# Key tiles from last to first with reversed queries, row maxima per query tile, the last group of heads in two sweeps, and spectral norms by wide products

## Chip, cores and metric

The kernel runs on all 8 cores of one Trainium2 chip, one launch. The metric is the device time of the slowest core in microseconds. Each core works by itself, on the same program with its own inputs; there is no exchange between cores.

## What is computed

The input is 2 batches of 2048 tokens with 256 features. Four residual stages follow each other, each on a layer-normalised input: causal attention with 16 heads of 16 features, a mixture of 8 experts (2 per token) with a shared expert, a gate, and the same mixture once more. The change touches only the attention:

```python
def sn_dense(x, W, u, sigma_param):
    v = W @ u;    v = v / norm(v)
    u2 = W.T @ v; u2 = u2 / norm(u2)
    sigma = einsum('c,cd,d->', v, W, u2)
    return x @ (sigma_param[0] / sigma * W)
qkv = sn_dense(batch, W_qkv, u_qkv, sigma_qkv)
att = einsum('bhqd,bhkd->bhqk', q, k) * hd ** (-0.5)
att = softmax(where(causal == 0, big_neg, att), axis=-1)
x = einsum('bhqk,bhkd->bhqd', att, v)
x = sn_dense(x, W_proj, u_proj, sigma_proj)
...
x = x + attn_a(layernorm(x)); x = x + ffn(layernorm(x))
x = x + attn_b(layernorm(x)); x = x + ffn(layernorm(x))
```

## The kernel before

**Who works on what.** Four cores share a batch. A core owns every fourth query, 512 of them in 4 query tiles of 128, and sees all 2048 keys in 16 key tiles of 128 (or 4 key chunks of 512). So a key tile is seen by the queries from column 32 j on (j the key tile). Matrices are split into a high and a low part, and three fp32r matmuls make one fp32 product (`three`).

**Prologue.** The tokens come in five blocks, the queries first, then the key chunks 0 to 3. Each is normalised, transposed on TensorE, and projected to keys or queries (`project`) and values (`project_values`). The keys of the first group of heads go straight to the tile `kp`, the rest through DRAM. The spectral norms run beside this: `sig_sums` on ScalarE makes W u (row sums `vr`), TensorE squares and sums them (`norms`), multiplies the scaled vector back through W in 16 narrow matmuls (`back_product`) and sums again (`sigmas`); VectorE and GpSimd do the small steps between. From this comes `exp_scale`, which the first exponential needs.

**Maxima.** Softmax needs each query's maximum first. Per group of 4 heads there are 40 maxima: a matmul of a query tile with a key chunk into one of three PSUM banks (`ring`), and a VectorE reduction into `part`, with a mask where the chunk holds the diagonal. `STREAM` lists them in order, group by group. When all 40 of a group are there, `group_maxima` folds them into `mneg`, a "turn" on TensorE transposes that, ScalarE copies it to `mneg_t`, and a DMA issued by ScalarE writes it as an extra row of the queries `qp`. A step of the next group may start when that row has landed. The first 49 items of the stream (`PROLOGUE`) stand ahead of the first step; 20 of them are mixed with the projections (`EARLY`), the rest are handed out to the steps by `stream_slots` in proportion to a step's cost.

**Steps.** A group has 16 steps, one per key tile, j from 0 to 15, so widths fall from 512 to 32 columns. A step is: the scores of 4 heads on TensorE into `ps2` (`scores`), an exponential on ScalarE into `pr`, a triangular mask on GpSimd, and two steps later (`LAG`) four value matmuls on TensorE (`values`), which also sum the row through a column of ones. Steps of 256 columns or less ("joined") put all 4 heads in one double bank and take one exponential, wider ones two. TensorE's queue is written out by hand: in each step scores of the first pair, a maximum, scores of the second pair, a maximum, the values of two steps ago, the other maxima.

**Beside it.** During the steps ScalarE and GpSimd split the expert weights piece by piece (`PREP`), and SyncE's queue loads them. A group's outputs are copied to `osb` by VectorE in the second step of the next group; the row sums go out by DMA to be inverted on 128 lanes and come back (`sums_out`, `sums_back`); the third group's are inverted in place by VectorE. In the last group the first half of the queries is complete after step 8, and its normalisation, projection and layer norm start while the other steps run. Then the feed-forward part begins.

## Time and profile before

| | us |
|---|---|
| median of 3 runs (lowest, highest) | 416.3 (416.19, 421.94) |
| profiled execution, time | 416.16 |
| its span, slowest core (core 4) | 414.4 |
| spans of the 8 cores | 408.1 to 414.4 |
| median core of each die | 411.5 and 412.6 |
| granted TensorE clock, mean by core | 0.951 to 0.970 |

The time of an execution is the span from the first to the last instruction of the slowest core and a little around it. The profile was taken on that core. A line L764 is line 764 of the kernel. "PE" is TensorE, "DVE" VectorE, "ACT" ScalarE, "POOL" GpSimd, "SP" SyncE; a "q" behind an engine's name is its queue issuing a DMA. Matmuls overlap, so the time from one start to the next tells more than a duration.

### The profile page before, as it was taken

To read this page: it belongs to the slowest core of one execution; us is meant where nothing else is said; L and a number is where in the kernel's file an instruction comes from. 1 tells how busy PE (TensorE), PEld (TensorE's weight loads), DVE (VectorE), ACT (ScalarE), POOL (GpSimd) and SP (SyncE) were. 2 spreads that over 40 slices of the span, in tenths; PEclk is the share of its full clock that TensorE was granted. 3 is DMA by queue.
4 is the path that set the end of the run, shared out by engine and by line. 5 is a ranking of instruction groups with operands and counts; after the bars stand their busy time and mean duration, and the time that the engine had idled before them with its cause. 6 is when DMAs were issued, how large, how long until landed. Compare 5 with 4: busy or idle time off the path is not lost.

```text
span 414.4 us, 7447 instructions; the slowest of 8 cores (408.1 to 414.4 us)
## 1 busy us (share of the span) xinstructions
PE 383.5 (93%) x2774; PEld 309.1 (75%) x2774; DVE 270.1 (65%) x658; ACT 215.7 (52%) x381; POOL 149.8 (36%) x215
## 2 busy tenths in 40 slices
PE   0769899899999999999889799999999999999996
PEld 0558679365455455455479699899999999999995
DVE  2476766988888888732546875486954769554433
ACT  3567510067777777778728353535445363543330
POOL 8273231414423624621647820031332314322231
PEclk9989987579999999989969899999999999999999
DMA  7766558089312002040091000000000000000000
GB/s 201 188 186 218 192 162 164 1 235 203 92 39 78 1 4 79 2 153 2 0 258 66 0 2 2 0 2 0 2 2 0 2 2 0 2 2 25 2 2 25
DMA packets 13927, 26.87 MB, mean 65 GB/s; under 512 B 3227, under 2 KB 7668, under 8 KB 13300
## 3 DMA queue, kind: packets, MB, share of 16 engines
q1 hardware_dynamic: 13282, 26.22, 22.9%
q8 instruction: 22, 0.36, 0.4%
q10 hardware_dynamic: 610, 0.18, 0.3%
q14 instruction: 13, 0.11, 0.1%
HBM read 18.99 MB, written 5.78 MB: 60 GB/s over the span
## 4 chain that ended last, share of the span: by engine, by line
PE 70%; DVE 15%; ACT 5%; DMA 4%; issue 3%; POOL 1%; SPq 1%; DVEq 0%; ACTq 0%
PE bank L966 9%; PE ps L872 8%; PE ps L873 8%; PE ps L874 8%; PE bank L1006 6%; PE bank L872 6%; PE ps L989 5%; PE bank L874 5%; PE bank L873 5%; DMA xs<-xk_in 4%; DVE part L1297 3%; PE ps L986 3%; PE ps L937 1%; DVE bank L1294 1%; PE bank L1152 1%
## 5 line engine op out<-in xcount | busy, mean ns | idle before, releaser
L872 PE MATMUL ps<-xtf,whi 128*128 128x256 f32 x320 | 91.4, 286 | 0.3 <-DVE hf L1533 0.3
L873 PE MATMUL ps<-xtf,whi 128*128 128x256 f32 x320 | 90.8, 284 | 0.0
L874 PE MATMUL ps<-xtf,w_lo 128*128 128x256 f32 x320 | 90.8, 284 | 0.0
L669 POOL TENSOR_TENSOR hh<-hf,hh 128x512 fp32r<-128x512 f32 x30 | 39.4, 1312 | 118.3 <-ACT hh L848 118.3
L966 PE MATMUL bank<-kp,qp 97*128 97x512 f32 x160 | 68.4, 468 | 3.5 <-DVE part L1297 1.8
L1297 DVE TENSOR_REDUCE part<-bank 128x1 f32<-128x512 f32 x96 | 61.4, 685 | 10.8 <-PE bank L966 10.6
L787 ACT ACTIVATE pr<-ps,exp_scale 128x1024 f32<-128x1024 f32 (+7 forms) x64 | 55.9, 924 | 20.6 <-PE ps L989 20.2
L872 PEld LDWEIGHTS ps<-xtf,whi 128*128 128x128 f32 x320 | 61.8, 193 | 0.9 <-DVE hf L1533 0.7
L873 PEld LDWEIGHTS ps<-xtf,whi 128*128 128x128 f32 x320 | 61.7, 193 | 0.0
L874 PEld LDWEIGHTS ps<-xtf,w_lo 128*128 128x128 f32 x320 | 61.6, 193 | 0.0
L1533 DVE SCALAR_TENSOR_TENSOR hf<-ps,b,sil 128x256 f32<-128x256 f32 x80 | 34.9, 478 | 39.2 <-PE ps L874 26.1
L848 ACT ACTIVATE hh<-hf 128x512 fp32r<-128x512 f32 x40 | 25.3, 632 | 65.9 <-DVE hf L1533 65.9
L966 PEld LDWEIGHTS bank<-kp,qp 97*128 97x128 f32 x160 | 31.6, 206 | 26.4 <-DVE part L1297 14.7
L574 POOL TENSOR_TENSOR w_lo<-w_raw,whi 128x256 fp32r<-128x256 f32 x60 | 44.5, 758 | 11.7 <-ACT whi L690 11.5
L1452 DVE SCALAR_TENSOR_TENSOR x<-bank,gate,x 128x256 f32<-128x256 f32 x80 | 34.9, 478 | 20.9 <-PE bank L874 20.8
L636 POOL TENSOR_SCALAR_AFFINE_SELECT pr<-pr 128x128 f32<-128x128 f32 x64 | 20.5, 323 | 76.4 <-ACT pr L787 59.9
L872 PE MATMUL bank<-whi,hh 128*128 128x256 f32 x160 | 47.3, 296 | 0.6 <-DVE x L1452 0.6
L1294 DVE CUSTOM_DVE_ANT_0 bank<-bank,mask_max 128x512 f32<-128x512 f32 x64 | 43.0, 712 | 6.8 <-PE bank L966 6.5
L838 ACT ACTIVATE sil<-ps,b 128x256 f32<-128x256 f32 x80 | 33.3, 467 | 26.4 <-PE ps L874 26.2
L873 PE MATMUL bank<-w_lo,hh 128*128 128x256 f32 x160 | 45.8, 286 | 0.0
L874 PE MATMUL bank<-whi,hh 128*128 128x256 f32 x160 | 45.7, 286 | 0.0
L989 PE MATMUL ps<-qp,kp 98*128 98x512 f32 (+7 forms) x128 | 36.9, 376 | 1.1 <-DMA qp<-mneg_t 0.5
(199 smaller groups left out, 670.3 us busy)
## 6 DMA issues: line engine op xcount, KB each, us to landing
w_raw<-wffn_in SPq DMA_DIRECT2D x10, 768.0 KB, 5.5
kp<-k_split SPq DMA_DIRECT2D x9, 512.0 KB, 10.6
k_split<-kst SPq DMA_DIRECT2D x8, 512.0 KB, 3.6
xs<-xk_in SPq DMA_DIRECT2D x4, 512.0 KB, 11.5
qp<-q_split SPq DMA_DIRECT2D x24, 64.0 KB, 5.1
kp<-kst SPq DMA_DIRECT2D x24, 64.0 KB, 2.1
q_split<-kst SPq DMA_DIRECT2D x2, 512.0 KB, 3.7
wq<-wqkv_in SPq DMA_DIRECT2D x3, 256.0 KB, 9.4
```

Source lines behind the costliest of these rows:

```text
L574: pool.tensor_tensor(piece_of(wlo, wd_lo, piece), piece_of(wraw, wd_raw, piece), piece_of(whi, wd_hi, piece).bitcast(f32), ALU.subtract).t ...
L669: pool.tensor_tensor(hh[u % HRING][1][:, :, :], hf[u % 2][:, :, :], hh[u % HRING][0][:, :, :].bitcast(f32), ALU.subtract).then_inc(s_hlo, 1)
L787: act.activation(pr[k % PRING][:, 2 * r:2 * r + 2, w0:CH], ps2[r][:, :, w0:CH], ACT.Exp, scale=exp_scale[:, 0:1]).then_inc(s_ex2, 1)
L872: pe.matmul(out_ap, lh, rh, start=start, stop=False)
L873: pe.matmul(out_ap, lh, rl, start=False, stop=False)
L874: return pe.matmul(out_ap, ll, rh, start=False, stop=stop)
L966: pe.matmul(psum[:, :], qp[g % RING][0:MROW, query_place(h), s * P:(s + 1) * P], kp[0:MROW, (HPG * g + h) // 2, c * CH:(c + 1) * CH], star ...
L989: mm = pe.matmul(ps2[r][:, s, c0:CH], keys_, qp[g % RING][0:ROWS, query_place(2 * r + s), c0:CH], start=True, stop=True)
L1294: dve.tensor_tensor_reduce(out=ring[i % RING][:, :], in0=ring[i % RING][:, :], in1=mask_max[:, :], scale=1.0, scalar=-3e38, op0=ALU.add, o ...
L1297: dve.tensor_reduce(part[g % 2][:, h, s, c:c + 1], ring[i % RING][:, :], AX.X, ALU.max).then_inc(s_mx, 1)
L1452: i = dve.scalar_tensor_tensor(xs_, py[u % 2][:, t * D:(t + 1) * D], gate[ph % 2][:, t, e:e + 1], xs_, ALU.mult, ALU.add)
L1533: i = dve.scalar_tensor_tensor(hf[u % 2][:, k, :], ps2[u % 2][:, 1, k * HALF:(k + 1) * HALF], b13[:, 1, KC * e + k:KC * e + k + 1], sil[u ...
```

## The change

1. The queries of a core are reversed on the host, and its output is turned back. Key tile j is now seen by the first 512 - 32 j columns, and the steps of a group run from j = 15 (32 columns, computed on 128) to j = 0 (512 columns).
2. The maxima run tile by tile. There are 16 tiles (4 groups of 4), with 16, 12, 8 and 4 maxima. Each has its own fold on VectorE, transpose of 4 columns, copy and DMA of a row of 4 x 128. A step waits for the row of the last tile that its columns touch (`tile_needed`): the step 0 of a group for its first tile, steps 4, 8 and 12 for the others. The first items of the stream are a mix of tiles 0 and 1. `PROLOGUE` is now 33 items: 30 maxima, one turn, two folds.
3. Which step carries which items is set by a planner that adds up costs of both engines, with the turn of a tile due two steps before its use.
4. The last group runs in two sweeps, queries 0 to 255 over 16 key tiles and queries 256 to 511 over 8: 72 steps instead of 64, all of the last group's joined.
5. The outputs of a group are copied by ScalarE, and the third group's sums also go out and back by DMA.
6. Spectral norms: the row sums, broadcast as the stationary operand, are multiplied with W in wide fp32 matmuls (2 of 512 and 2 of 256 columns for the first weight, 4 of 256 for the second), ScalarE squares and sums the result, and 6 one-column matmuls give the norm of the row sums. The second and third round trips are gone.
7. Steps without a diagonal skip the mask on GpSimd. The last key chunk's second pair is loaded from ScalarE's queue. The sets of `EARLY` hold 16 items instead of 20.

```diff
-BANKS = [(s, c, h) for c in range(QT) for s in range(c, QT) for h in range(HPG)]
...
+QB = QN // KT
+HALF = QN // 2
+MINW = 256
+SWEEPS = [(g, 0, CH) for g in range(NG - 1)] + [(NG - 1, 0, HALF), (NG - 1, HALF, CH)]
+NSWEEP = len(SWEEPS)
+Step = namedtuple("Step", "sweep g j lo hi top first last")
+def seen(j):
+    return CH - QB * j
+STEPS = []
+for _i, (_g, _lo, _hi) in enumerate(SWEEPS):
+    _js = [j for j in reversed(range(KT)) if seen(j) > _lo]
+    for _j in _js:
+        _h = min(_hi, seen(_j))
+        STEPS.append(Step(_i, _g, _j, _lo, _h, max(_h, _lo + MINW // 2), _j == _js[0], _j == 0))
+NSTEP = len(STEPS)
+END = [sum(st.sweep <= i for st in STEPS) for i in range(NSWEEP)]
+START = [0] + END[:-1]
...
+TILES = []
+for _g, _lo, _hi in SWEEPS:
+    TILES += [(_g, s) for s in range(_lo // P, _hi // P)]
+NTILE = len(TILES)
+def tile_needed(k):
+    return TILES.index((STEPS[k].g, (STEPS[k].top - 1) // P))
+def banks(t):
+    return [("max", t, c, h) for c in range(QT - TILES[t][1]) for h in range(HPG)]
...
+FOLD_AFTER, TURN_AFTER = 1, 2
+_first, _second = banks(0), banks(1)
+_order = _first[:3 * HPG] + _second[:2 * HPG] + _first[3 * HPG:] + _second[2 * HPG:]
+for _t in range(2, NTILE):
+    _order += banks(_t)
+_after = {}
+for _n, (_, _t, _, _) in enumerate(_order):
+    if all(x[1] != _t for x in _order[_n + 1:]):
+        _after.setdefault(_n + FOLD_AFTER, []).append(("fold", _t))
+        _after.setdefault(_n + TURN_AFTER, []).append(("turn", _t))
 STREAM = []
-for _g in range(NG):
-    for _b in range(NBANK):
-        STREAM.append((_g, _b))
-        if _g > 0 and _b == TURN_AT:
-            STREAM.append((_g - 1, "turn"))
-STREAM.append((NG - 1, "turn"))
+for _n, _item in enumerate(_order):
+    STREAM += [_item] + _after.pop(_n, [])
+for _n in sorted(_after):
+    STREAM += _after[_n]
+NMAX = len(_order)
...
+EARLY = {2: (0, 2), 3: (3, 3), 4: (4, 4)}
+EARLY_ALL = sum(map(sum, EARLY.values()))
+LEAD = 5
+PROLOGUE = turn_at(0) + 1 + LEAD
...
+    pe, dve, i = 0.0, 0.0, PROLOGUE
+    for k in range(NSTEP):
+        due = turn_at(tile_needed(min(k + 2, NSTEP - 1)))
+        if STEPS[k].sweep == NSWEEP - 2 and k >= END[NSWEEP - 2] - 3:
+            due = len(STREAM) - 1
+        pe += step_cost(k)
+        while i < len(STREAM) and (i <= due or dve <= pe + AHEAD_DVE):
+            x = STREAM[i]
+            if x[0] != "fold" and TILES[x[1]][0] >= RING and k < END[TILES[x[1]][0] - RING] + 3:
+                break
+            if x[0] == "max":
+                pe = max(pe, dve - AHEAD_DVE) + MAX_PE
+                dve = max(dve, pe) + (MAX_DIAG if x[2] == QT - 1 - TILES[x[1]][1] else MAX_DVE)
+            slots[k].append(i)
+            i += 1
...
+                if diagonal(k):
+                    pool.wait_ge(s_ex2, 2 * k + 2)
+                    block_ = pr[k % PRING][:, :, st.hi - QB:st.hi]
+                    pool.affine_select(out=block_, in_=block_, compare_op=ALU.is_ge, fill=0.0, base=SEEN + CPB * (QB - 1),
+                                       pattern=[[0, HPG], [-CPB, QB]], channel_multiplier=-1).then_inc(s_msk, 1)
...
+            back = tr[:, :, :].rearrange("p a c -> p (a c)")
+            act.wait_ge(s_sig, 2)
+            for n, cols in enumerate((slice(0, 3 * D), slice(3 * D, 4 * D))):
+                i = act.activation(back[:, cols], back[:, cols], ACT.Square, accum_out=ss[:, n:n + 1])
+            i.then_inc(s_sig, 1)
...
+                t = STREAM[i][1]
+                g, s = TILES[t]
+                if t > 0:
+                    act.wait_ge(s_m, 16 * t)
+                act.wait_ge(s_mt, t + 1)
+                act.activation(mneg_t[:, :], ring[USE[i] % RING][0:HPG, 0:P], ACT.Copy).then_inc(s_mts, 1)
+                act.wait_ge(s_mts, t + 1)
+                act.dma_start(qp[g % RING][MROW:ROWS, :, s * P:(s + 1) * P].bitcast(f32),
+                              mneg_t[:, :].bitcast(f32)).then_inc(s_m, 16)
...
+            def outputs(g):
+                act.wait_ge(s_pv, END[g])
                 if g > 0:
-                    act.wait_ge(s_m[g - 1], 16)
-                act.wait_ge(s_mt, g + 1)
-                act.activation(mneg_t[:, :], ring[i % RING][0:HPG * QT, 0:P], ACT.Copy).then_inc(s_mts, 1)
-                act.wait_ge(s_mts, g + 1)
-                act.dma_start(qp[g % RING][MROW:ROWS, :, :].rearrange("o h (i q) -> o (h i) q", q=P).bitcast(f32),
-                              mneg_t[:, :].bitcast(f32)).then_inc(s_m[g], 16)
+                    act.wait_ge(s_am, g)
+                act.activation(osb[:, :], po[:, :], ACT.Copy).then_inc(s_oc, 1)
...
+            def back_product(part_):
+                if part_ == 0:
+                    pe.wait_ge(s_sig, 1)
+                    pe.wait_ge(s_xlo, NSEQ)
...
+                if part_ < 2:
+                    cols = slice(0, CH) if part_ == 0 else slice(CH, 3 * D)
+                    for k in range(KC):
+                        pe.matmul(to[:, cols], v(k), wq[:, k, cols], start=(k == 0), stop=(k == KC - 1))
+                elif part_ == 2:
+                    for k in range(NG):
+                        pe.matmul(to[:, 3 * D:4 * D], v(KC + k), wp_raw[:, k, :], start=(k == 0), stop=(k == NG - 1))
+                else:
+                    pe.wait_ge(s_klo, (NSEQ - 1) * KC + 1)
+                    for n, (k0, k1) in enumerate(((0, KC), (KC, KC + NG))):
+                        for k in range(k0, k1):
+                            mm = pe.matmul(norm_ps[:, n:n + 1], v(k), vr[:, k:k + 1], start=(k == k0), stop=(k == k1 - 1))
...
+                if r == 0 and (k == 0 or tile_needed(k) > tile_needed(k - 1)):
+                    pe.wait_ge(s_m, 16 * (tile_needed(k) + 1))
...
+                to, c0 = (po, 0) if st.sweep < NSWEEP - 1 else (po_b, HALF)
                 for h in range(HPG):
-                    lhs = vt[:, j, VW * (HPG * g + h):VW * (HPG * g + h) + 32]
-                    rows = slice(32 * h, 32 * h + 32)
-                    if g < NG - 1:
-                        mm = pe.matmul(po[rows, w0:CH], lhs, pr[k % PRING][:, h, w0:CH], start=(j == 0), stop=(j == KT - 1))
-                    else:
-                        if w0 < HALF:
-                            mm = pe.matmul(po[rows, w0:HALF], lhs, pr[k % PRING][:, h, w0:HALF],
-                                           start=(j == 0), stop=(j == KT // 2 - 1))
-                        w1 = max(w0, HALF)
-                        mm = pe.matmul(po_b[rows, w1 - HALF:HALF], lhs, pr[k % PRING][:, h, w1:CH],
-                                       start=(j == 0), stop=(j == KT - 1))
+                    mm = pe.matmul(to[32 * h:32 * h + 32, st.lo - c0:st.hi - c0], vt[:, st.j, VW * (HPG * st.g + h):VW * (HPG * st.g + h) + 32],
+                                   pr[k % PRING][:, h, st.lo:st.hi], start=st.first, stop=st.last, skip_group_check=True)
...
+            others = {taken: (2,), taken + 1: (3,)}
+            last_values = {taken + 2: 0, taken + 4: 1}
...
+            def fold(t):
+                dve.wait_ge(s_mx, maxes_to(last_max(t)))
+                if t >= 2:
+                    dve.wait_ge(s_mt, t - 1)
+                dve.tensor_reduce(mneg[t % 2][:, :], part[t % 4][:, :, 0:QT - TILES[t][1]], AX.X, ALU.max, negate=True).then_inc(s_pm, 1)
...
-                if k == NSTEP - KT + F_COPY:
-                    outputs(g)
-                    dve.wait_ge(s_oc, g + 1)
-                    sums(g, slice(0, CH), osb[:, :])
-                    scaled(g, slice(0, CH), osb[:, :])
-                    low(g, slice(0, CH))
...
-        own = [xk, np.ascontiguousarray(x[b, r::CPB]), krow, live]
+        own = [xk, np.ascontiguousarray(x[b, r::CPB][::-1]), krow, live]
```

**TensorE, end of the prologue.** The order of its instructions before; L966 is a maximum, L937 to L944 the norms, L957 the turn, L989 scores of a step.

```order
L966 MATMUL bank<-kp,qp 128x512
L937 MATMUL ps_0<-vn,wp_raw 128x1 x4
L966 MATMUL bank<-kp,qp 128x512 x3
L944 MATMUL ps_0<-u2s,ones 128x2
L966 MATMUL bank<-kp,qp 128x512 x10
L957 MATMUL bank<-ident,mneg 16x128
L966 MATMUL bank<-kp,qp 128x512 x5
L989 MATMUL ps_0<-qp,kp 128x512 x2
```

The same place after the change: L1055 is a maximum, L1046 a turn, L1070 the scores of a joined step.

```order
L1055 MATMUL bank<-kp,qp 128x512 x6
L1046 MATMUL bank<-ident,mneg 4x128
L1055 MATMUL bank<-kp,qp 128x512 x4
L1070 MATMUL ps_0<-qp,kp 128x2x128
L1046 MATMUL bank<-ident,mneg 4x128
L1070 MATMUL ps_0<-qp,kp 128x2x128
L1055 MATMUL bank<-kp,qp 128x512 x3
```

Six maxima now stand between the last values and the first turn, four behind it, and the second turn stands inside the first step.

**TensorE, the end of a group's steps and the first steps of the next.** Before, with buffer numbers: `bank4` takes values (L1006), `ps2` scores, `bank5` to `bank7` maxima.

```order
L957 MATMUL bank5<-ident,mneg 16x128
L986 MATMUL ps2_0<-qp0,kp 128x2x128
L966 MATMUL bank6<-kp,qp2 128x512
L1006 MATMUL bank4<-pr1,vt 32x192 x4
L986 MATMUL ps2_1<-qp0,kp 128x2x128
L966 MATMUL bank7<-kp,qp2 128x512
L986 MATMUL ps2_1<-qp0,kp 128x2x128
L1006 MATMUL bank4<-pr2,vt 32x160 x4
```

After, steps 18 to 20 of the second sweep (L1094 is values):

```order
L1070 MATMUL ps2_0<-qp1,kp 128x2x128
L1055 MATMUL bank6<-kp,qp1 128x512
L1094 MATMUL bank4<-pr1,vt 32x32 x4
L1055 MATMUL bank7<-kp,qp1 128x512
L1046 MATMUL bank5<-ident,mneg1 4x128
L1070 MATMUL ps2_1<-qp1,kp 128x2x128
L1055 MATMUL bank6<-kp,qp1 128x512
L1070 MATMUL ps2_1<-qp1,kp 128x2x128
L1094 MATMUL bank4<-pr2,vt 32x64 x4
L1070 MATMUL ps2_0<-qp1,kp 128x2x160
```

Before, four steps lay between a group's turn and the step that needs its row. Now the turn in step 18 has one step behind it; the scores of 160 columns are step 20's, which need it.

**ScalarE, the same places.** Before: L782 and L787 are exponentials, L762 the copy of the turned maxima.

```order
L782 ACTIVATE pr0<-ps2_0,exp_scale 128x4x128
L762 ACTIVATE mneg_t<-bank5 16x128
L764 DMA qp1<-mneg_t 1x16x128
L782 ACTIVATE pr1<-ps2_1,exp_scale 128x4x96
L782 ACTIVATE pr2<-ps2_0,exp_scale 128x4x64
```

After: L864 and L869 are exponentials, L847 the copy of the outputs, L837 that of the turned maxima.

```order
L869 ACTIVATE pr0<-ps2_1,exp_scale 128x1024
L864 ACTIVATE pr1<-ps2_0,exp_scale 128x4x32
L864 ACTIVATE pr2<-ps2_1,exp_scale 128x4x64
L847 ACTIVATE osb<-bank4 128x512
L864 ACTIVATE pr0<-ps2_0,exp_scale 128x4x96
L837 ACTIVATE mneg_t<-bank5 4x128
L839 DMA qp1<-mneg_t 1x4x128
L864 ACTIVATE pr1<-ps2_1,exp_scale 128x4x128
```

The copy of the outputs and a turn now stand between exponentials of the first steps of a sweep.

## Rows read from the trace of the kernel before

**Rows 1.** The page, busy us (share of span) and instructions of each engine.
```profile
...
PE 383.5 (93%) x2774; PEld 309.1 (75%) x2774; DVE 270.1 (65%) x658; ACT 215.7 (52%) x381; POOL 149.8 (36%) x215
...
```

**Rows 2.** Windows: length, busy us (count) PE PEld DVE ACT POOL, clock, DMA share, GB/s.
```profile
...
84.50:116.00 31.50, 31.50 (x203) 18.00 (x201) 26.44 (x59) 22.94 (x34) 11.43 (x24) 0.94 0.74 174
116.00:147.30 31.30, 30.94 (x221) 17.14 (x217) 27.68 (x64) 23.24 (x36) 13.48 (x26) 1.00 0.13 40
147.30:178.60 31.30, 29.89 (x216) 16.69 (x216) 23.96 (x52) 22.89 (x34) 14.40 (x28) 1.00 0.08 28
178.60:202.30 23.70, 23.09 (x223) 12.77 (x224) 8.79 (x11) 19.27 (x26) 5.74 (x17) 0.93 0.17 67
...
```

**Rows 3.** Timeline, prologue's end: start us, us, engine, line, work, count [idle before <-releaser].
```profile
...
72.37 0.70 DVE L1294 CUSTOM_DVE_ANT_0 bank<-bank,mask_max 128x512 f32<-128x512 f32 x1 [1.38 <-PE bank L966]
...
74.11 4.93 PE L966 MATMUL bank<-kp,qp 97*128 97x512 f32 x8
...
80.91 0.37 PE L957 MATMUL bank<-ident,mneg 128*16 128x128 f32 x1
...
81.31 0.27 ACT L762 ACTIVATE mneg_t<-bank 16x128 fp32r<-16x128 f32 x1 [15.69 <-PE bank L957]
...
81.61 0.58 ACTq L764 DMA_DIRECT2D qp<-mneg_t  x1
...
83.49 0.36 SPq L513 DMA_DIRECT2D wd_raw<-wd_in  x1
...
85.45 2.33 ACT L787 ACTIVATE pr<-ps,exp_scale 128x1024 f32<-128x1024 f32 x2 [3.87 <-PE ps L989]
...
```

**Rows 4.** Line 764 by itself, the DMA of the turned maxima, all four.
```profile
...
DMA to landing us min/median/max: 1.8/1.8/3.5
```

**Rows 5.** Timeline of TensorE, a prologue piece and the second group's end.
```profile
...
57.65 0.86 PE L966 MATMUL bank<-kp,qp 97*128 97x512 f32 x3
...
143.34 0.53 PE L1006 MATMUL bank<-pr,vt 128*32 128x192 f32 x8
143.80 0.39 PE L986 MATMUL ps<-qp,kp 98*128 98x256 f32 x1
...
144.47 0.48 PE L1006 MATMUL bank<-pr,vt 128*32 128x160 f32 x8
...
147.69 0.73 PE L989 MATMUL ps<-qp,kp 98*128 98x512 f32 x2 [0.52 <-DMA qp<-mneg_t]
...
```

**Rows 6.** Timeline of VectorE, start of the second group.
```profile
...
117.00 3.88 DVE L1297 TENSOR_REDUCE part<-bank 128x1 f32<-128x512 f32 x6 [0.26 <-PE bank L966]
120.80 0.68 DVE L1316 COPY osb<-bank 128x512 f32<-128x512 f32 x1
...
```

**Rows 7.** Timeline of ScalarE, narrow steps of the last group.
```profile
...
196.59 1.11 ACT L782 ACTIVATE pr<-ps,exp_scale 128x1024 f32<-128x1024 f32 x1 [0.34 <-PE ps L986]
...
198.80 0.41 ACT L690 ACTIVATE whi<-w_raw 128x256 fp32r<-128x256 f32 x1
...
```

**Rows 8.** Windows of four us; PEclk is the third number from the end.
```profile
...
66.00:70.00 4.00, 4.00 (x24) 3.70 (x24) 2.76 (x5) 0.00 (x0) 0.00 (x0) 0.71 1.01 188
78.00:82.00 4.00, 3.38 (x6) 1.24 (x5) 3.92 (x17) 0.27 (x1) 2.85 (x1) 0.50 0.00 0
86.00:90.00 4.00, 4.00 (x14) 2.95 (x13) 3.41 (x6) 3.11 (x4) 0.32 (x1) 0.73 1.05 316
184.00:188.00 4.00, 4.00 (x33) 2.17 (x36) 3.92 (x4) 2.02 (x3) 0.31 (x1) 0.60 0.00 0
...
```

**Rows 9.** Timeline of SyncE's queue, the sums of the first group going out.
```profile
...
121.51 2.43 SPq L498 DMA_DIRECT2D dsum<-osb  x4
...
133.36 2.45 SPq L506 DMA_DIRECT2D rden<-dsum  x4
...
```

**Rows 10.** Timeline of VectorE, the last group.
```profile
...
183.19 3.35 DVE L1319 RECIPROCAL rden<-osb 128x512 f32<-128x512 f32 x1
...
198.52 1.76 DVE L1319 RECIPROCAL rden<-bank 128x256 f32<-128x256 f32 x1 [2.81 <-PE bank L1013]
...
```

399 lines of the change are left out of this document (169 added, 230 removed).

## Prediction

> **What bounds the kernel now.** I read the page's busy table first: TensorE is busy 93% of the span, VectorE 65%, ScalarE 52% [rows 1]. Such shares mix stages, so the next view is the table by stage [rows 2]. The change touches the first half, up to the hand-over to the feed-forward part near 208 us. From 84.5 to 178.6 us there are three groups of heads, each 31.3 to 31.5 us long. In the first two TensorE hardly rests, VectorE is busy 26.4 and 27.7 us and ScalarE 23 us. The fourth group has no maxima left; VectorE is nearly free there and TensorE still works. So attention is held by TensorE's own queue, which is strictly in order, with VectorE close behind. Ahead of it lies the prologue, where the timeline shows the opposite: TensorE hands over maxima at VectorE's pace (eight in 4.93 us), and ScalarE starts its first exponential only at 85.45 us, after 49 items of the stream [rows 3].
>
> **What the change does to the path, in terms I can add.** All are against this profiled execution, whose time of 416.16 us is its span of 414.4 plus 1.8 around it, and 0.1 below the median of 416.3.
>
> *Earlier start.* The stream ahead of the first step shrinks from 48 maxima and a turn to 30 maxima, a turn and two folds. VectorE's pace is 0.64 us a maximum (six in 3.88, the last lasting 0.68) [rows 6]: 18 fewer are 11.6 us. The norm chain also shortens. Near 70 us TensorE put eight narrow products in front of a maximum and VectorE idled 1.38 us for it, twice (one of the two rows stands in rows 3). The new wide products stand before the last values, two thirds of them ahead of the point where TensorE waits for VectorE anyway. Their price is not in the trace: 2560 columns of fp32 in all lie between 1.2 us (five at the 0.23 us of a 512-column fp32r maximum) and 6.1 us (the eight pieces of the values over 192 columns take from 143.34 to 143.80, so 0.46 x 2560/192) [rows 5]; I take the upper end, since the values are plain fp32 too. They fit. So the start moves by 11.6 + 2.8 = 14.4 us, to a first exponential at 71; between 12 (the new products stall VectorE as the old did) and 17 (everything ahead of them also slides, by 4 maxima less in the interleaved part). Tile 0 now needs the last key chunk too, but its four maxima there are the 21st to 24th of the stream, behind twenty that need other chunks; nothing for it, and 1 us if the chunk is late.
>
> *Work that no longer hides in the prologue.* TensorE must now issue 18 more maxima among the steps: three in 0.86 us with a last of 0.40 is 0.23 each [rows 5], +4.1. Twelve more transposes of folded maxima at about 0.15 of issue, and eight more steps in the last group (the same columns, some padding, about 0.2 of fixed time each): +3.4.
>
> *New waits for a tile's row.* This is the biggest term and the least certain. A turn takes a transpose (80.91 to the copy at 81.31), the copy (0.27), and the DMA, issued at 81.61 and awaited by the load queue until 83.49 [rows 3]; the landings are 1.8 us at the least and in the median, 3.5 at most [rows 4]. That is 2.6 us from transpose to use. Today there are four, and at 147.69 TensorE is seen to wait for one, 0.52 us [rows 5]. After the change sixteen are needed, and the narrow steps come first in a group. From the listing of the order: in step 18 the turn of tile 5 stands behind three maxima, and step 20 needs it. Between them TensorE has one padded step with a maximum, 0.67 us as from 143.80 to 144.47, and 64 columns of values, some 0.25 by the 0.46 of 192 and the fixed part [rows 5]: 0.9 us. It stalls 1.7, and 0.8 before it since the fold waits for VectorE's second maximum. Step 22's turn, needed at 24, has 1.6 us of wider work behind it: 1.0 plus 0.8. Steps 34, 38 and 50 repeat this; steps 5, 13, 25, 30, 41 and 46 have wide work behind the turn and cost nothing. The sum is 3 x 2.5 + 2 x 1.8 = 11.1. In steps 34 and 50 seven maxima stand in one step: six on VectorE are 3.9 us against 1.6 of TensorE's work, 2.3 each, 4.6 together, of which half may be caught up by maxima already in the ring's three banks. I take 14 in all. The lower end is 6 (VectorE runs ahead as far as the ring allows), the upper 20 (every third landing like the 3.5).
>
> *ScalarE.* It gets 12 more copies with a DMA issue each (0.27 + 0.58 from rows 3) and three copies of the outputs. In the wide steps exponentials, a weight piece and a turn reach 18 to 19 us a group, as much as TensorE needs; in the eight equal steps of 256 columns, 1.11 + 0.41 [rows 7] is 1.5 us against 1.25 of TensorE. I take +3, between 0 and 5. Behind the output copy waits the exponential of the third step of a group, which is the shortest kind.
>
> *Clock.* The granted clock is 0.71 at 66 to 70 us, 0.50 at 78 to 82 and still 0.73 at 86 to 90 [rows 8]: the lower of the two levels (1.2 GHz of 2.4) lasts into dense work. Before, TensorE had one-column products and then maxima at VectorE's pace. Today 4 us of steps are run at the lower level; afterwards it is likely the first eight steps, where about 4 us of columns would double. Net +1.7, between 0 and 6.
>
> *What goes away.* The output copy on VectorE in the middle of maxima, 0.68 [rows 6], twice; the waits of TensorE for the row at two group ends, 0.5 to 1 each [rows 5]; in the last group the copy and the plain reciprocal of 3.35 us [rows 10], around which TensorE ran short and its clock fell to 0.60 for four us [rows 8], 1.6 for the clock and some 2.5 for the rest. Sum -7 (5 to 8). The path by DMA that replaces it issues four rows out in 2.43 us and as many back in 2.45 [rows 9]; since the steps after a group's end are now short, VectorE may wait at the reciprocal or at the spread, 0 to 1.5 us each; I take nothing, covered by ten maxima of 0.64. On SyncE's queue an expert's weights go between the two; the second expert of the third group starts later but is first used after the steps. The hand-over is the same as now: half 0 is complete eight steps before the end in both, and the chain from its reciprocal (198.52, rows 10) on is unchanged.
>
> **The sum:** -14.4 + 4.1 + 3.4 + 14 + 3 + 1.7 - 7 = +4.8, so 421.0 us. Since 8.3 us are 2% of this kernel, about what a measurement can tell from no change, this reads as no change.
>
> **Rivals.**
> 1. The waits are covered. TensorE's queue may fare better than I reckon: if VectorE keeps the ring full and the DMAs land at 1.8, the tile term is 3, ScalarE and the clock cost nothing and the last group gives its 8 back: -14.4 + 7.5 + 3 - 8 = -11.9, 404.3. For it: VectorE needs only 0.64 x 130 = 83 us behind the start. Against it: TensorE must pass the turn before it can pass the next maximum. 30%.
> 2. The lower clock level returns in every narrow stretch. It is one mechanism, in steps 16 to 23, 32 to 39 and 48 to 55: a stall of 2 us twice, small matmuls between. About 8 us of columns each would double, the stalls hide half: 3 x 4 = +12, 433, slower than before. It decides where TensorE rests in a narrow stretch as it did ahead of 184 us, where the clock fell to 0.60 [rows 8]. Against it: the narrow steps of today ran inside the groups whose mean was 1.00 [rows 2]. The Trainium skill, page TensorE: Matmul & The Clock Gate, section HAM oscillation, has a kernel that waits for a transfer in every tile of its loop and is put back to half rate each time; by that rule this rival would be the rule and 433 the time. 16%.
> 3. ScalarE becomes the bound: it is in order too, and each of 16 turns holds it until TensorE has passed the maxima ahead. At 0.6 us a turn more than taken this adds 9: 430, and stalls would move from the DMA to the exponentials. 11%.
> 4. The forecast's own case, 43%, from 413 to 427.
>
> That the change does not do what it says, the start staying where it is, the order of the stream nearly excludes; with the start at its 12 the sum is 423.
>
> **How the numbers follow.** Ends of all terms at once, with rival 1 below them at 3 for the tile term, would be 402 and 438; 403 to 431 leaves out a fifth: the far third of rival 1 (0.10) and over half of rival 2 (0.10). Faster by over 2% (below 408): four fifths of rival 1, 0.24. Slower by over 2% (above 424.6): nine tenths of rivals 2 and 3 and a seventh of the forecast's own case, 0.24 + 0.06 = 0.30. The rest, 0.46, is no change. The predicted time is that of the likeliest case.
>
> **What the profile of the changed kernel would show.** First exponential near 71 us (the start); TensorE waiting for the row DMA at the fourth or fifth step of the second, third and fourth sweep, 1.5 to 2.5 us each (the tile term); VectorE's last maximum near 187 (the stages' sum up to the eighth step of the fourth sweep); the granted clock in the first eight steps; the hand-over some 5 us later than now; the feed-forward part unchanged in length. I am wrong if TensorE's waits in the narrow stretches are under 1 us, or if the wide stretches, which I hold equal, gain from having 22 maxima instead of 27.

## The result, and the profile of the changed kernel

The changed kernel takes 476.4 us (median of 4 runs, 474.4 at the least) against 419.1 for the kernel before on the same chip: 1.138 times as long, 95% interval 1.122 to 1.153. One execution of each kernel, of 493.1 and 449.9 us, fell in a slower state of the chip, and the ratio is taken without them. The forecast was 421, at most 431. The profiled execution took 475.35 us, its span is 473.6; the spans of the eight cores are 462 to 474, their mean clocks 0.85 to 0.87.

The page of the changed kernel: busy times, then the granted clock in tenths in 40 slices of 11.8 us.

```profile
PE 420.8 (89%) x2760; PEld 321.8 (68%) x2760; DVE 267.0 (56%) x652; ACT 224.2 (47%) x400; POOL 151.2 (32%) x216
...
PEclk9989895555965895569587898999999999999999
...
```

Against [rows 1] TensorE is busy 37 us longer with 14 instructions fewer, VectorE 3 us less, ScalarE 8.5 us more with 19 instructions more. So TensorE's instructions have become longer, and the clock's row says why: slices at 5 are at the lower of the two levels, 1.2 GHz. By sweep (windows: length, busy PE PEld DVE ACT POOL, clock, DMA share, GB/s):

```profile
76.90:125.90 49.00, 42.30 (x203) 23.45 (x206) 24.32 (x50) 24.06 (x37) 11.71 (x25) 0.59 0.50 116
125.90:169.50 43.60, 40.22 (x220) 21.43 (x216) 25.84 (x60) 25.22 (x39) 13.73 (x26) 0.73 0.08 24
169.50:218.00 48.50, 44.76 (x224) 23.65 (x222) 28.44 (x64) 25.02 (x38) 13.29 (x26) 0.68 0.05 18
218.00:253.20 35.20, 29.93 (x185) 13.38 (x184) 15.49 (x39) 18.04 (x27) 9.52 (x17) 0.77 0.15 47
253.20:268.50 15.30, 12.68 (x118) 8.13 (x114) 5.71 (x14) 6.24 (x9) 3.17 (x9) 0.83 0.21 61
268.50:473.00 204.50, 197.31 (x1573) 189.98 (x1572) 124.89 (x318) 92.37 (x186) 65.31 (x65) 0.98 0.04 15
```

These answer to [rows 2]: where three groups took 31.3 to 31.5 us at a clock of 0.94 to 1.00, the sweeps take 49.0, 43.6 and 48.5 at 0.59 to 0.73. The last group (two sweeps) takes 50.5 us; the feed-forward part behind it has not changed. A table of four-us windows shows how a sweep goes:

```profile
120.00:124.00 4.00, 4.00 (x25) 2.06 (x27) 3.33 (x5) 3.28 (x4) 1.20 (x3) 1.00 0.02 5
...
136.00:140.00 4.00, 4.00 (x23) 1.96 (x22) 2.27 (x6) 2.21 (x3) 1.28 (x3) 0.50 0.00 0
...
152.00:156.00 4.00, 4.00 (x16) 2.35 (x16) 2.67 (x6) 2.06 (x4) 2.10 (x3) 0.50 0.01 2
...
160.00:164.00 4.00, 4.00 (x27) 2.23 (x27) 2.87 (x8) 3.66 (x6) 2.56 (x4) 1.00 0.00 0
...
176.00:180.00 4.00, 1.69 (x14) 1.31 (x15) 1.82 (x4) 0.95 (x2) 0.31 (x1) 0.83 0.57 197
180.00:184.00 4.00, 4.00 (x24) 2.17 (x24) 2.21 (x5) 1.77 (x3) 0.31 (x2) 0.50 0.00 0
...
204.00:208.00 4.00, 4.00 (x19) 2.30 (x15) 1.88 (x4) 2.48 (x5) 1.04 (x2) 0.50 0.00 0
...
212.00:216.00 4.00, 4.00 (x22) 2.28 (x21) 2.73 (x6) 2.64 (x5) 0.62 (x2) 1.00 0.01 2
```

In the second and third sweep the clock falls early and returns only in the widest steps. In the first it is low from the prologue on, as in the kernel before: 0.60 at 72 to 76 us, 0.50 from there to 116. In the window 152 to 156 TensorE is recorded as always busy and gets 16 matmuls done; at 160 it gets 27. The steps at the low level are not the narrow ones alone. In the second sweep those of 288 to 384 columns, from 144.07 us on, are run at 0.50 too, and the first scores at the upper level again are those of 416 columns:

```profile
158.70 0.54 PE L1075 MATMUL ps<-qp,kp 98*128 98x416 f32 x2
```

In the timeline the falls have their causes in front of them (last column: idle before, and what ended it):

```profile
75.84 0.55 PE L1070 MATMUL ps<-qp,kp 98*128 98x256 f32 x1 [1.37 <-DMA qp<-mneg_t]
84.97 0.63 PE L1070 MATMUL ps<-qp,kp 98*128 98x320 f32 x1 [3.17 <-DMA qp<-mneg_t]
97.87 0.85 PE L1075 MATMUL ps<-qp,kp 98*128 98x288 f32 x2 [3.53 <-DMA qp<-mneg_t]
...
133.51 0.41 PE L1070 MATMUL ps<-qp,kp 98*128 98x320 f32 x1 [2.01 <-DMA qp<-mneg_t]
...
174.03 1.79 PE L1055 MATMUL bank<-kp,qp 97*128 97x512 f32 x3 [0.17 <-DVE part L1347]
176.68 0.27 PE L1046 MATMUL bank<-ident,mneg 128*4 128x128 f32 x1 [0.86 <-DVE mneg L1332]
179.30 0.64 PE L1070 MATMUL ps<-qp,kp 98*128 98x320 f32 x1 [1.63 <-DMA qp<-mneg_t]
```

A tile's row is waited for at the fifth step of each later sweep, as reckoned, 1.6 to 2 us. In the first sweep two rows are waited for 3.2 and 3.5 us, issued at 77.49 and 88.92 us. They share the time with SyncE's bulk loads, of which the DMA view of 76 to 105 us shows the largest group (count, size, median us from issue to landing). That they are late for these loads is what loads_late tests:

```profile
kp<-k_split SPq DMA_DIRECT2D x6, 512.0 KB, 13.7
```

In all, TensorE idles 13.7 us for rows; before it was 0.5.

### The profile page after: what moved, and what is told of

Same layout as the page of the kernel before. It is cut to its first block, busy times and chain, and to the rows that moved or that the text cites. A ratio compares the mean times of both kernels' runs of the same rounds, so it can differ in the third digit from the quotient of the medians.

```text
span 473.6 us, 7527 instructions; the slowest of 8 cores (461.8 to 473.6 us)
## 1 busy us (share of the span) xinstructions
PE 420.8 (89%) x2760; PEld 321.8 (68%) x2760; DVE 267.0 (56%) x652; ACT 224.2 (47%) x400; POOL 151.2 (32%) x216
## 4 chain that ended last, share of the span: by engine, by line
PE 69%; DVE 11%; DMA 10%; ACT 4%; issue 4%; POOL 1%; SPq 1%; DVEq 0%; ACTq 0%
PE bank L1094 9%; PE bank L1055 9%; PE ps L956 7%; PE ps L957 7%; PE ps L958 7%; DMA qp<-mneg_t 6%; PE ps L1075 6%; PE ps L1070 5%; PE bank L956 5%; PE bank L958 4%; PE bank L957 4%; DMA xs<-xk_in 4%; DVE bank L1347 2%; PE bank L1227 1%; DVE hf L1561 1%
## 5 line engine op out<-in xcount | busy, mean ns | idle before, releaser
L1350 DVE TENSOR_REDUCE part<-bank 128x1 f32<-128x512 f32 x96 | 64.4, 688 | 47.3 <-PE bank L1055 46.7
L957 PE MATMUL ps<-xtf,whi 128*128 128x256 f32 x320 | 90.7, 283 | 0.0
L1055 PE MATMUL bank<-kp,qp 97*128 97x512 f32 x160 | 82.0, 540 | 3.7 <-DVE part L1350 1.9
L734 POOL TENSOR_TENSOR hh<-hf,hh 128x512 fp32r<-128x512 f32 x30 | 39.4, 1314 | 118.6 <-ACT hh L932 118.6
L1347 DVE CUSTOM_DVE_ANT_0 bank<-bank,mask_max 128x512 f32<-128x512 f32 x64 | 43.7, 706 | 32.2 <-PE bank L1055 32.1
L957 PEld LDWEIGHTS ps<-xtf,whi 128*128 128x128 f32 x320 | 61.6, 193 | 0.0
L864 ACT ACTIVATE pr<-ps,exp_scale 128x1024 f32<-128x1024 f32 (+7 forms) x48 | 38.5, 803 | 44.4 <-PE ps L1070 41.4
L1055 PEld LDWEIGHTS bank<-kp,qp 97*128 97x128 f32 x160 | 39.2, 252 | 27.8 <-DVE part L1350 12.9
L1094 PE MATMUL bank<-pr,vt 128*32 128x256 f32 (+15 forms) x576 | 57.2, 481 | 0.0
L869 ACT ACTIVATE pr<-ps,exp_scale 128x576 f32<-128x576 f32 (+7 forms) x48 | 43.1, 926 | 28.1 <-PE ps L1075 26.8
L1070 PE MATMUL ps<-qp,kp 98*128 98x256 f32 (+4 forms) x96 | 42.7, 478 | 11.8 <-DMA qp<-mneg_t 10.2
L956 PE MATMUL bank<-whi,hh 128*128 128x256 f32 x160 | 47.2, 295 | 0.4 <-DVE x L1480 0.4
## 6 DMA issues: line engine op xcount, KB each, us to landing
kp<-k_split SPq DMA_DIRECT2D x9, 512.0 KB, 11.1
xs<-xk_in SPq DMA_DIRECT2D x4, 512.0 KB, 13.4
```

The source lines that it names most:

```text
L734: pool.tensor_tensor(hh[u % HRING][1][:, :, :], hf[u % 2][:, :, :], hh[u % HRING][0][:, :, :].bitcast(f32), ALU.subtract).then_inc(s_hlo, 1)
L869: act.activation(pr[k % PRING][:, 2 * r:2 * r + 2, st.lo:st.hi], ps2[r][:, :, st.lo:st.hi], ACT.Exp, scale=exp_scale[:, 0:1]).then_inc(s_e ...
L956: pe.matmul(out_ap, lh, rh, start=start, stop=False)
L957: pe.matmul(out_ap, lh, rl, start=False, stop=False)
L1055: pe.matmul(psum[:, :], qp[g % RING][0:MROW, query_place(h), s * P:(s + 1) * P], kp[0:MROW, (HPG * g + h) // 2, c * CH:(c + 1) * CH], star ...
L1070: mm = pe.matmul(to, keys_, qp[g % RING][0:ROWS, r:HPG:2, st.lo:st.top], start=True, stop=True)
```

## The experiments

Theory A, formed from this profile: a stall of TensorE, of a kind that the reversed order puts into narrow steps, drops its clock, and behind it narrow steps keep it low until the wide ones; the clock is then most of the 57 us. Theory B: order, turns and stalls cost by themselves, and the low clock has another cause. Theory C: the loads that rows lie behind are the first sweep's loss. Each comparison is with the kernel before on the same chip (medians of 415.4 to 417.7 us).

### Rows earlier, filled waits, later loads

**rows_early:**

```diff
-        due = turn_at(tile_needed(min(k + 2, NSTEP - 1)))
+        due = turn_at(tile_needed(min(k + 6, NSTEP - 1)))
```

> The changed kernel with each tile's row due six steps ahead of its use instead of two (the planner's due time alone; the same 130 maxima in the steps). Theory A (each stall of TensorE on a row's transfer drops its clock to the lower level, which then lasts 15 to 30 us): the five stalls of 1.8 to 2.3 us in sweeps 2 to 4 go (10 us) and with them the low stretches 133-157, 178-209 and 226-240 us (20 us and more), so about 440 us. Theory B (the low clock comes from something else, such as the maxima and wide products together, and the stalls cost only themselves): about 465 us, the granted clock in the wide stretches still 0.50. The first group's two long waits (7.4 and 8.9 us) may stay in both.

Measured: 454.0 us, 1.091 times before (1.082 to 1.100). The second and third sweeps are 36.8 us each, at a clock of 1.00 but for one dip in each (0.95 in the mean), and the some 20 us that this edit gives back are the largest gain of a single edit. Above A's 440. The first sweep still takes 51.6 us, with the clock low from 70 to 119. A bunch of six maxima and the turn behind it still make a dip. And a new stall came into the last group: the row of tile 14 lay behind an expert's load, ScalarE waited for it ahead of the next turn, and TensorE for ScalarE, 3.2 us. The timeline of this run, TensorE, and the windows around it:

```profile
215.50 1.22 PE L1070 MATMUL ps<-qp,kp 98*128 98x512 f32 x2 [3.23 <-ACT pr L864]
```

```profile
204.00:208.00 4.00, 3.85 (x45) 2.24 (x44) 2.46 (x8) 2.92 (x5) 0.92 (x3) 1.00 0.04 6
...
212.00:216.00 4.00, 0.77 (x9) 0.50 (x2) 1.81 (x3) 1.93 (x3) 0.48 (x1) 0.75 0.71 225
216.00:220.00 4.00, 4.00 (x21) 1.08 (x21) 0.09 (x1) 2.87 (x4) 0.98 (x2) 0.50 0.08 31
```

**filler:**

```diff
+                if r == 0 and (k == 0 or tile_needed(k) > tile_needed(k - 1)):
+                    if k > 0:
+                        for _ in range(8):
+                            pe.matmul(ps2[b][:, 0, :], kp[0:MROW, ...], qp[g % RING][0:MROW, 0, :], ...)
+                    pe.wait_ge(s_m, 16 * (tile_needed(k) + 1))
```

> The changed kernel in which TensorE, ahead of each wait for a tile's row but the first, runs eight 512-column products of columns that are there already, into the bank that the awaited scores overwrite (their results are not used): 1.7 us at full clock. The rows land no sooner. Theory A: the clock stays at the upper level in sweeps 2 to 4, so about 445 to 455 us though work was added. Theory B: no gain, 475 to 485 us.

Measured: 480.6 us median, 471.1 in the profiled execution. A's number is missed, and the median lies in B's range: the products themselves take 0.2 to 0.4 us each, there are 120 of them (TensorE is busy 429.9 us), and the clock was kept in one of the three sweeps only. In that one it bears A out: 1.00 from 104 to 164 us, through the second sweep's narrow steps, in which the changed kernel fell. The next fall, at 168 us and lasting to 189, has no wait for a row ahead of it but a bunch of seven maxima, one product for each 0.7 us of VectorE. So waits for rows are not the only thing behind which the clock falls.

**loads_late** (and no weight piece before step 9):

```diff
-            sp.wait_ge(s_m, 16)
+            sp.wait_ge(s_m, 4 * 16)
```

> The changed kernel with SyncE's bulk loads (down projection, experts, keys of groups 3 and 4, queries) held until the first group's four rows have landed, and the weight pieces of the first group moved from steps 5-13 to 9-15, since they need those loads. Theory C (the two waits of 7.4 and 8.9 us at steps 4 and 8 are transfers of rows that queue behind the bulk loads): both fall to about 2 us and the time to about 463 us; if the first group's clock also rises as it is stalled less, 455. Rival (the rows are late because TensorE and VectorE make them late): the waits stay at 7 to 9 us, 475 us.

**loads_late2** (no weight piece in the first group at all):

> As loads_late, but with no weight piece in the first group at all (the 26 pieces lie in steps 2 to 14 of the second and third sweep), since there ScalarE waited 5 us at step 9 for a weight that the held load had made late. Theory C: the first group takes about 40 us instead of 49 (44.3 in loads_late), nothing else changes, about 465 us. Rival (the clock takes it back: the first group runs at the lower level either way and the later sweeps fall at their own stalls): 470 to 475 us.

Measured: 472.6 and 472.3 us, 1.139 and 1.131 times before. C is half right. The two long waits are gone, the first sweep of loads_late2 takes 39.4 us (72.63 to 111.99) instead of 49. But in loads_late ScalarE waited 3.24 us for a weight instead, and in loads_late2 the held loads met the next two rows, which are in narrow steps:

```profile
110.65 0.58 PE L1070 MATMUL ps<-qp,kp 98*128 98x256 f32 x1 [3.77 <-DMA qp<-mneg_t]
124.03 0.64 PE L1070 MATMUL ps<-qp,kp 98*128 98x320 f32 x1 [3.18 <-DMA qp<-mneg_t]
```

The second sweep then took 51.2 us. The same bytes must be moved somewhere, and a small transfer that meets them is late wherever that is. The Trainium skill, page SBUF — State Buffer, section "Can I just issue two DMAs to hit both halves?", says that the transfers of all queues run on the same 16 engines; the trace of the changed kernel agrees, since its rows go through ScalarE's queue and the loads through SyncE's, and TensorE went on with those two rows 7.5 and 8.9 us after their issue, against landings of 1.8 [rows 4].

**no_collisions** (rows_early and loads_late2, and the last expert loads behind the last row):

> rows_early and loads_late2 together, and SyncE's two expert loads ahead of the last sweeps held until the last row has landed (in rows_early the row of tile 14 lay behind a load of 3 MB, ScalarE waited 2.9 us for it and TensorE 3.2, and the clock was low from 212 to 235 us). Theory A (stalls, then the clock behind them): first group 40 us instead of 51.6, last sweeps 9 us shorter, about 433 us. Theory B (order and turns cost by themselves): above 445 us.

Measured: 455.0 us, no better than rows_early, far from A's 433 and in the range of B. The first two sweeps take 47.4 and 43.7 us; in them the clock fell at 104 and 128 us with no idle time of TensorE over 0.9 us ahead of it, behind bunches of maxima and their turns. The last group's load, held back, was late for a weight piece: ScalarE waited 4.58 us for that and TensorE 4.25 for ScalarE, until 222.6, and the clock fell there again.

### What a stall costs in the kernel before

**before_wait** and **before_wait2:**

```diff
+                if k % KT == 4:
+                    act.dma_start(probe[:, :], ident[0:HPG * QT, :]).then_inc(s_probe, 16)
 ...
+                if j == 4 + 1 and r == 1:
+                    pe.wait_ge(s_probe, 16 * (g + 1))
```

> The kernel before, with one wait more per group: ScalarE starts a transfer of 16 rows of 512 bytes after the exponentials of the group's fifth step, and TensorE waits for it ahead of the second half of the sixth step's scores, a stall of about 2 us in a wide step. Theory A: each stall drops the clock for 15 to 30 us, 8 us or so lost each beside the stall: 445 to 460 us. Theory B: the stalls alone, 4 x 2 us: about 425 us, clock in the wide stretches as before.

> The kernel before with a wait for a small transfer as in before_wait, but only in groups 2 to 4, away from the bulk loads, and ahead of the first half of the sixth step's scores, so that TensorE stalls 1.5 to 2 us in each (in before_wait the three of these groups stalled it 0.2 us only; the one in the first group 7.9 us). Theory A in its strong form (any stall of 2 us lowers the clock for 15 to 30 us): about 440 us. Weaker form (it takes more than that: a stall and thin work beside it, as in narrow steps): 420 us, clock in groups 2 to 4 at the upper level.

Measured: 428.3 us, 1.030 times before (1.024 to 1.036), and 419.7, 1.006 (1.001 to 1.010). (before_wait2 has `r == 0`, and no wait in the first group.) As a price for four stalls the first is no test: three of them come to 0.4 us together. The fourth lay behind the bulk loads:

```profile
108.18 0.92 PE L995 MATMUL ps<-qp,kp 98*128 98x352 f32 x2 [7.86 <-DMA probe<-ident]
```

An 8 KB transfer took 9.8 us there, the clock was at 0.50 from 104 to 116 us, and that one stall with the fall behind it made nearly all of the 13 us. In before_wait2 the stalls came to 1.7 us in all, 1.0 at the longest; 2.3 us were lost. So the strong form of A falls: a wait of a microsecond in a wide step costs about itself.

**before_stall**, and **stall_late_step** with `== 10` and `j == 10 + 1`:

```diff
+                if k % KT == 4 and k >= KT:
+                    act.dma_start(probe_s[0:96, :], k_s[0, 0:96, :]).then_inc(s_probe, 16)
 ...
+                if j == 4 + 1 and r == 1 and g > 0:
+                    pe.wait_ge(s_probe, 16 * g)
```

> The kernel before with a copy of 768 KB from HBM to HBM that ScalarE starts after the exponentials of the fifth step of groups 2 to 4, for which TensorE waits ahead of the second half of the sixth step's scores: a stall of about 3 us in a wide step, surrounded by dense work. Theory A: the clock falls at each and rises again within 4 to 12 us, since the steps behind are dense (it rose in 4 us at 84 us in the kernel before, and took 20 to 30 us where narrow steps followed): 3 x (3 + 2 to 5 us), 432 to 440 us. Strong form (30 us low wherever it happens): 450 us. Rival (a stall costs itself alone): 426 us.

> before_stall with the copy started six steps later, after the group's eleventh step, so that the stall lies in the narrow steps at the end of groups 2 to 4 instead of in their wide ones. If it is the work behind a stall that decides how long the clock stays low, the fall here lasts through the last narrow steps and ends in the wide ones of the next group, 10 to 16 us instead of 8 to 12; but at the narrow steps ScalarE sets the pace and a low clock costs less. Theory A: 430 to 440 us, near before_stall's 435. If the place in the group does not matter at all: the stalls alone, 3 x 4.5 us, 430 us. Strong form (narrow steps turn any fall into 25 us at half speed): 450 us.

Measured: 435.2 us, 1.046 (1.040 to 1.052), and 445.2 us, 1.074 (1.064 to 1.084). Windows of before_stall around its first stall (4.8 us), then of core 4 of stall_late_step around its first (3.5 us):

```profile
128.00:132.00 4.00, 0.43 (x3) 0.07 (x1) 1.21 (x2) 0.85 (x1) 0.65 (x1) 0.99 0.41 86
132.00:136.00 4.00, 2.80 (x11) 0.99 (x11) 0.69 (x1) 1.15 (x2) 0.91 (x2) 0.50 0.00 0
136.00:140.00 4.00, 4.00 (x20) 2.51 (x16) 2.92 (x9) 1.90 (x3) 0.47 (x3) 0.50 0.01 1
140.00:144.00 4.00, 4.00 (x22) 2.40 (x19) 1.68 (x3) 1.79 (x3) 1.55 (x3) 0.73 0.02 2
144.00:148.00 4.00, 4.00 (x28) 2.03 (x26) 4.00 (x11) 2.74 (x4) 1.89 (x5) 1.00 0.00 0
```

```profile
148.00:152.00 4.00, 4.00 (x24) 1.99 (x24) 0.82 (x3) 2.26 (x4) 0.62 (x2) 0.59 0.02 6
...
156.00:160.00 4.00, 4.00 (x24) 2.47 (x24) 2.04 (x4) 2.23 (x3) 0.31 (x1) 0.50 0.00 0
...
164.00:168.00 4.00, 4.00 (x14) 2.32 (x15) 3.48 (x8) 2.31 (x4) 0.42 (x2) 0.50 0.02 2
168.00:172.00 4.00, 4.00 (x25) 1.76 (x17) 2.38 (x6) 1.83 (x4) 0.92 (x2) 0.85 0.63 197
```

On core 4, the slowest of before_stall, the three stalls are 12.4 us together; its span is 433.6 us against 414.4 for the slowest core before, so the clock took 6.8. On core 4 of stall_late_step they are 10.4 us, the span is 438.8, and the clock took 14. The middle one of all eight cores says the same: spans of 429.0 and 438.6 against 411.7, stalls of 9.9 and 11.1, so some 7 and 16 us by the clock, 2.5 and 5 a stall. I had expected about the same total in both, 430 to 440. The place of a stall decides its price, twofold here.

How long the low level lasts is less simple than A has it. Behind the three stalls of before_stall it lasts about 10, 7 and 7 us on core 4, behind those of stall_late_step 20, 13 and 7. The 20 us are the last narrow steps of one group and then the widest three of the next, 512, 480 and 448 columns, at half the clock:

```profile
165.83 0.95 PE L995 MATMUL ps<-qp,kp 98*128 98x448 f32 x2
```

So wide steps do not raise the clock at once wherever they stand, and "low until the wide ones" is too simple. What is shown is that the place of the stall in the order matters, not which property of the work behind it.

### An even pace

**even_pace** (no_collisions, with other slots):

```diff
+    for k in range(54):
+        done += costs[k]
+        to = round(left * done / sum(costs))
+        while i < len(STREAM) and (n < to or STREAM[i][0] != "max"):
+            n += STREAM[i][0] == "max"
```

> no_collisions with the 100 later maxima paced evenly by the steps' costs (1 or 2 in a narrow step, 3 or 4 in a wide one) instead of in bunches of 6 or 7 by due time; rows are ready three steps or more ahead of their use. Theory A: a bunch (TensorE has one product per 0.7 us of VectorE) and the turn behind it (TensorE waits 0.9 us for the fold) lower the clock too, so without bunches each sweep takes about 31.5 us as before and the time is 408 to 418 us, no more than the kernel before. Theory B: 36 us a sweep stay, 428 us or more.

Measured: 438.5 us, 1.052 (1.046 to 1.058), 16.5 less than no_collisions and 20 more than expected. The second sweep is what A asks for: 32.4 us at a clock of 1.00. The first is not, 44.9 us at 0.63, with no idle time of TensorE in it over 0.8 us; it had fallen in the prologue and did not rise until about 107. The third fell behind a stall of 1.57 us.

**warm_start**, **smooth** and **warm_smooth:**

```diff
-                max_item(i)
+                max_item(i, 3 if i >= PROLOGUE - 14 else 1)    # warm_start: the product is run three times
...
-                load_expert(KEYS_FREE[g][0])                   # smooth, and weight pieces in wide steps only
                 sums_back(g)
-                for e in KEYS_FREE[g][1:]:
+                sp.wait_ge(s_m, QT * (g + 2) * 16)
+                for e in KEYS_FREE[g]:
```

> even_pace in which TensorE runs each of the last 14 products for maxima ahead of the first scores three times, into the same bank (VectorE reads the last; the first two are work for nothing). There TensorE has one product of 0.2 us per 0.7 us of VectorE, and the clock falls at 68 to 72 us. Theory A (thin work lets the clock fall, and the narrow steps that come first in the reversed order keep it low until the wide ones: from 68 to 106 us in even_pace): the clock stays at 1.00 into the first sweep, which takes 33 to 36 us instead of 44.9, and the time is 427 to 431 us instead of 438.5. Rival (the first sweep is slow for other reasons, or the clock falls anyway in its narrow steps): 437 to 440 us.

> even_pace with ScalarE's weight pieces in the wide steps alone (from the group's seventh step, the eleventh in the first) and each group's expert loads held until the next group's rows have landed. In even_pace ScalarE, late by four such pieces and 1.2 us of waiting for a row behind an expert load, stalled TensorE for 1.57 us at 163.5 us, and the clock was low from 165 to 183 us. Theory A: the third sweep takes 32.5 us instead of 41.4, and the last group 1 to 2 us less: 427 to 430 us. Theory B: 436 to 440 us.

> warm_start and smooth together. Theory A: 415 to 420 us, so level with the kernel before; the time that the order and the turns per tile cost is then all the clock's. Theory B: 430 us or more.

Measured: 438.8, 440.4 and 436.4 us, all at 1.05. All three times miss A's and lie with the rivals (430 us or more for the last). In the sweep that each edit aimed at, A's mechanism holds: in warm_start the first sweep takes 31.5 us (first exponentials at 76.44 and 107.97 on the slowest core), 13 less than in even_pace, bought with work that is thrown away, and in smooth the third takes 32.5 us. The first two lines are even_pace, the last two warm_start:

```profile
68.00:72.00 4.00, 2.94 (x7) 1.44 (x7) 3.75 (x15) 0.31 (x2) 1.50 (x12) 0.74 0.78 137
...
84.00:88.00 4.00, 4.00 (x16) 1.90 (x15) 2.21 (x5) 1.44 (x2) 0.31 (x1) 0.50 0.00 1
```

```profile
72.00:76.00 4.00, 3.59 (x16) 2.47 (x16) 3.58 (x15) 0.27 (x1) 3.10 (x13) 1.00 0.39 56
...
84.00:88.00 4.00, 4.00 (x30) 2.26 (x30) 3.20 (x7) 2.75 (x5) 0.61 (x2) 1.00 0.00 1
```

Between 84 and 88 us the one gets 16 matmuls done and the other 30. But the loads now meet the row of tile 5, since the sweep is sooner at its end; TensorE stalls 2.68 us at 115 us, and the second sweep, 46.4 us, gives the 13 us back. The same happens in smooth (second sweep 44.9 us, behind a stall of 1.43) and in warm_smooth (31.8, 45.6 and 32.5 us).

### The last loads, and the same program with and without the fall

**queries_late** (warm_smooth, and one load later) and **expert1_late** (that, one load more, and the weight pieces moved behind it):

```diff
                 sp.wait_ge(s_m, QT * (g + 2) * 16)
+                if g == 0:
+                    load_expert(1)          # expert1_late only
+                    load_queries(NG - 1)
```

> warm_smooth with the queries of the last group (six transfers of small pieces) loaded only after the next rows have landed. In warm_smooth the first sweep ran at the upper clock (31.8 us), but the row of tile 5 then lay 7.4 us behind these queries, TensorE waited 2.43 us for it at 112.4 us and its clock was low from 112 to 140 us. Theory A: the second sweep takes 32 us instead of 43, about 424 us; what is left is single falls in the last sweeps, different on each core, of which the slowest core sets the time. Rival (each stall that goes uncovers another in the same narrow steps): 433 us or more.

> queries_late with the load of the second expert (786 KB, then draining from 95 to 112 us) also held until the next group's rows have landed, and the weight pieces moved behind it. In queries_late one core had its row in time (stall 0.3 us, no fall, clock 0.996, span 411.3 us), the other seven stalled 1.4 to 2.4 us at 109 to 114 us and had the low clock for some 20 us behind it. Theory A: no core stalls there, the cores' spans lie at 411 to 420 us and the time at 418 to 423 us, level with the kernel before. Rival (other stalls in the narrow steps bring the fall back): 430 us or more.

Measured: 432.7 us, 1.039 (1.029 to 1.049), and 421.9 us, 1.017 (1.009 to 1.024). queries_late is the plainest evidence of the study, since its eight cores run the same program. Core 0, whose row came nearly in time, and core 5, which stalled 1.1 us longer for it:

```profile
109.21 0.42 PE L1066 MATMUL ps<-qp,kp 98*128 98x320 f32 x1 [0.30 <-DMA qp<-mneg_t]
109.84 0.64 PE L1066 MATMUL ps<-qp,kp 98*128 98x320 f32 x1 [1.42 <-DMA qp<-mneg_t]
```

The windows by sweep, of core 0 and then of core 5:

```profile
72.80:104.60 31.80, 30.71 (x214) 17.13 (x212) 27.55 (x62) 22.68 (x35) 9.63 (x22) 1.00 0.63 145
104.60:137.10 32.50, 31.59 (x223) 17.24 (x220) 27.52 (x64) 24.75 (x42) 14.66 (x28) 1.00 0.23 66
137.10:169.50 32.40, 31.21 (x224) 17.20 (x220) 27.34 (x64) 24.75 (x41) 14.67 (x28) 1.00 0.08 26
169.50:206.70 37.20, 31.05 (x292) 15.67 (x284) 14.21 (x37) 24.22 (x37) 12.97 (x26) 1.00 0.20 69
```

```profile
72.35:104.10 31.75, 30.66 (x214) 17.12 (x212) 27.52 (x62) 22.65 (x35) 9.61 (x22) 1.00 0.63 143
104.10:150.00 45.90, 44.06 (x224) 24.19 (x220) 28.64 (x64) 25.61 (x42) 14.59 (x28) 0.67 0.18 48
150.00:182.50 32.50, 31.32 (x224) 17.22 (x220) 27.42 (x64) 24.81 (x42) 14.64 (x28) 1.00 0.08 26
```

1.1 us more of stall in a narrow step became 13.4 us of sweep. All seven cores that stalled there, 1.25 to 2.46 us, had the low clock behind it, for some 18 to 31 us; core 0 alone had neither. Core 0 spans 411.3 us at a mean clock of 0.996, core 5 433.7 at 0.929. The slowest core is the kernel's time, so each fall that may or may not come costs almost as if it always came. With the second expert's load held too, A's forecast of 418 to 423 us was met in four of seven executions, 421.0 to 421.9 us, in which all cores span 411 to 420. The other three took 427.6 to 434.2. In the profiled one of 434.2, core 1 stalled 2.52 us for the same row, had the low clock to 142 us and spans 432.5 us, the other seven 413 to 422. So expert1_late is slower than the kernel before by 1.7%, and whether by more than 2% the interval leaves open. That is as near as these edits came; none beats it.

### The order alone

**group_rows** (even pace, loads and weight pieces as in smooth; group_rows_warm: the last 20 products three times, and the queries loaded as in queries_late):

```diff
-LEAD = 5
-PROLOGUE = turn_at(0) + 1 + LEAD
+LEAD = 8
+PROLOGUE = turn_at(QT - 1) + 1 + LEAD
...
-            transposed_max(turn_at(0))
+            for t in range(QT):
+                transposed_max(turn_at(t))
```

> The order alone: the changed kernel, even pace, but all four rows of a group there before its first step (the first group's 40 maxima ahead of the first scores, as in the kernel before), so that no narrow step can wait for a row. First exponential about 84 us. Theory A, order as its mechanism: the first sweep, at the lower clock from the prologue on, stays low until its wide steps, 40 to 44 us; the others 32: 435 us. Rival (the turns per tile did it, not the order): sweeps of 31.5 us, 425 us.

> group_rows with the last 20 products for maxima ahead of the first scores run three times, and the last group's queries loaded late. Theory A: the first sweep takes 32 us instead of 40 to 44 and no other stall is left in the narrow steps: 424 to 427 us. Rival (the reversed order costs some us a sweep at the upper clock too): 430 us or more.

Measured: 440.5 us, 1.056 (1.051 to 1.062), and 434.7 us, 1.044 (1.038 to 1.049). Without any wait for a row in a sweep, group_rows spends 39.0 us in the first (88.67 to 127.63 on core 1, low until 112) and 32.8 and 33.1 in the next two. Warmed, the first takes 29.5 (91.61 to 121.14, core 2). Both kernels start later than I had thought (88.67 and 91.61, not 84), with 48 maxima and four turns in the prologue, and are above their forecasts mostly by that. The 434.7 us of group_rows_warm are the rival's number (430 or more), but hardly for its reason: its three sweeps are 1.3 us longer together than the groups of [rows 2], while the start is 6 us later and the last group, in two sweeps, 9.5 us longer (187.1 to 225.3 on core 2).

**before_warm** (the same repetition, last 24, in the kernel before):

> The kernel before with each of the last 24 products for maxima ahead of the first scores run three times. Its clock is low from 66 to 88 us, where VectorE sets the pace of the maxima and the steps that follow are wide. Theory A (a low clock costs little where another engine sets the pace, and wide steps raise it at once): 413 to 416 us, at most 3 us won. Rival (the order makes no difference, and a warm start is worth 10 us here too, as in the first sweep of warm_start): 406 us.

Measured: 422.5 us, 1.012 (1.007 to 1.016), 5 us slower, though by less than 2%, so both forecasts are missed. Where the clock stayed up (three cores at 0.988 and above), the span is 411.7 to 411.8, no less than the middle core of the kernel before. Where it fell ahead of the first scores, the tripled products are slower than VectorE's pace and the first exponential comes at 94.45 instead of 87.16.

These four kernels together say what the order does to one and the same fall in the prologue. The first group from its first exponential to the next group's: group_rows and group_rows_warm, then the kernel before and core 0 of before_warm.

```profile
88.67:127.63 38.96, 38.52 (x206) 21.69 (x209) 25.93 (x58) 23.02 (x35) 8.97 (x22) 0.70 0.61 139
91.61:121.14 29.53, 28.78 (x205) 16.20 (x208) 25.07 (x59) 22.64 (x35) 8.93 (x22) 1.00 0.75 173
```

```profile
85.45:116.82 31.37, 31.37 (x203) 17.93 (x203) 26.23 (x58) 22.96 (x34) 11.74 (x25) 0.96 0.73 169
86.97:117.42 30.45, 30.33 (x203) 16.84 (x202) 26.41 (x59) 22.77 (x34) 11.75 (x25) 1.00 0.76 171
```

In the reversed order the fall costs 9.4 us, in the order of the kernel before 0.9 (1.1 and 1.5 on its cores 1 and 0). With the clock up, the first reversed sweep is no longer than the group it answers to.

## Why the prediction was wrong, by its steps

**The step that failed is the clock:** "Net +1.7, between 0 and 6". The rows for it were there, a low clock from 66 to 90 us around thin work [rows 8], and rival 2 had the mechanism with a chance of 16%; but it held the low level to the narrow steps (4 us a sweep) and let the wide ones raise it at once. In the changed kernel the level stays low through most of a sweep, 24 us from 134 and 30 from 179 us, steps of 288 to 384 columns included. Core 0 of queries_late gives the size: the order, the turns per tile and the split of the last group, at full clock and with rows in time, span 411.3 us against 473.6. Of the 62 us between them, 13.4 are waits for rows, and nearly all the rest is the clock, since TensorE is busy 420.8 us in the one and 374.2 in the other, for the same work and 28 repeated products more: 46 us, where the sum has 1.7 and rival 2 has 12. Part of the 46 us comes behind bunches of maxima, which no term had, and with the fall in the prologue, which the term ended at the first eight steps. The Trainium skill, page TensorE: Matmul & The Clock Gate, section HAM oscillation: a wait for a transfer in every tile of a loop puts the engine back to half rate each time. By that rule rival 2 was the case to expect; the trace agrees in the sweeps behind the first, with a fall at each wait of 1.6 to 2.0 us for a row, and the loss is far over the 12 us that I gave it.

What my reckoning left out is where in the order a fall comes. The same fall in the prologue costs 0.9 us in the old order and 9.4 in the reversed one. A stall cost some 2.5 us of clock in the sixth step of the old order and 5 in its twelfth (before_stall, stall_late_step), and 12 at a reversed sweep's fifth step (queries_late).

**Waits for tile rows, +14 (6 to 20):** right in place and, in the later sweeps, in size: 2.01, 1.63 and 2.0 at the fifth steps, 0.6 to 0.9 for the fold ahead of them. Row waits come to 13.7 and fold waits to 4.8, so 18.5 in all, within the range. But 8.1 of the row waits lie in the first group, for which the term has nothing. The wait of 3.17 us is for the turn inside the first step, which my list leaves out, the one of 3.53 for the turn of step 5, of which I wrote that it has "wide work behind the turn". I did not ask what else SyncE's queue had in flight.

**Earlier start, -14.4, at 71 us:** on the profiled core it is 76.94, so -8.5; over the eight cores it is 72.9 to 76.9 against 82.3 to 86.4, in the middle 10.4 earlier. So the 18 maxima fewer gave at most their 11.6, and nothing of the norms' 2.8 is seen. The wide products take 3.28, 1.03 and 1.89 us, as much as my upper end, but they do not fit in: VectorE idles 1.62 us at 62.76 behind the last of them, and 0.89, 0.97 and 1.17 up to 69 us. In group_rows, whose prologue has the old 48 maxima, the start is 3.2 us later than before, of which 2.5 are the folds of four turns instead of one.

**What goes away, -7:** not seen. Even on core 0 of queries_late the last group takes 37.2 us where the kernel before needs 28.7 (179.3 to 208.0): eight steps more, ScalarE's pace and stalls of up to 1.4 us. The +3.4, most of it for those steps, and the -7 should have been about +8.5 together. How the 8.5 divide among these causes no run shows.

**ScalarE, +3:** not separated; its waits show where it is late by a turn's transfer or a weight piece (rows_early, even_pace, no_collisions), 1.6 to 4.3 us each, and the clock falls behind them. **18 more maxima, +4.1:** at full clock the sweeps of core 0 of queries_late are 31.8, 32.5 and 32.4 us against 31.5, 31.3 and 31.3 [rows 2], so 2.6 in all. **The feed-forward part unchanged:** right, 205 us behind the hand-over against 206. VectorE's last maximum came at 241 us, not 187. The hand-over came at 268.5, 60 us later than before and not 5.

What stays open: what in the work behind a fall ends it, since steps of 512 columns ran at the low level in stall_late_step; why one core's fall lasts about 10 us and another's 28 behind stalls of 2.1 and 2.4 us (cores 5 and 2 of warm_smooth); and how much of the distance between 411 and 422 us in expert1_late is which late stall of the last group.

## What to carry to other kernels

Be wary of putting a stage's thinnest work first where something may stall there: here a fall ahead of the wide steps cost a tenth of one ahead of the narrow steps. Price a stall of TensorE by where it stands, from a run that puts one there, and a step by the slowest of all cores. Before adding small transfers on the path, list what bulk loads are in flight at those moments; holding the loads back only helps if they are not needed, and meet no other small transfer, a little later.

## What was not expected of the hardware

- A stall of 1.42 us for one core (0.30 for another, same program) decided between 45.9 and 32.5 us for a sweep of some 224 matmuls.
- TensorE was recorded as busy without a gap from 76 to 106 us in even_pace (4.00 of 4.00 in the windows), at 0.50 all the while: being busy by the record did not raise the clock, in narrow steps and in wide ones of up to 384 columns behind them.
- Work for nothing can shorten a stage: tripling 14 products made a sweep 13 us shorter (not the kernel, which lost it again in the next sweep), and in another place (before_warm) made a kernel 5 us longer.
- A transfer of 8 KB took 9.8 us to land beside bulk loads (before_wait), and 1.8 without them [rows 4].
